# Attention in units of 256 queries, with one exponential for all four heads

**Profiler page.** One profiled execution on the slowest core, in us unless ns is written; L12 is line 12 of the kernel. 1 busy time (PEld: TensorE's weight loads), 2 busy tenths in 40 slices (PEclk: granted clock), 3 DMA queues, 4 the chain that ended last, 5 costly groups with the idle time before them and its releaser, 6 DMA issues. The chain is left out here.

```text
span 502.8 us, 9221 instructions
## 1 busy us (share of the span) xinstructions
PE 441.8 (88%) x3418; PEld 219.8 (44%) x3418; DVE 379.0 (75%) x794; ACT 306.3 (61%) x470; POOL 244.2 (49%) x342
## 2 busy tenths in 40 slices
PE   1799969999999999999678959999899989889995
PEld 1464423333333333332232526746457444447774
DVE  4948987999999999999723474777856768885665
ACT  2377736787878787777567433154542656695662
POOL 5864726324241415151734291374673233596984
PEclk9999968999999999999999988999999999899998
DMA  8946600021414050502011310000000000000112
GB/s 277 317 147 176 175 22 0 3 72 40 101 33 113 20 126 11 127 9 62 3 24 44 68 21 0 1 2 1 1 0 1 1 1 1 2 1 1 43 42 85
DMA packets 23772, 27.35 MB, mean 54 GB/s; under 512 B 7312, under 2 KB 18576, under 8 KB 23728
## 3 DMA queue, kind: packets, MB, share of 16 engines
q1 hardware_dynamic: 22624, 25.85, 18.8%
q10 hardware_dynamic: 1104, 0.92, 0.7%
HBM read 17.97 MB, written 6.55 MB: 49 GB/s over the span
## 5 line engine op out<-in xcount | busy, mean ns | idle before, releaser
L1378 DVE TENSOR_REDUCE parts<-ps 128x1 f32<-128x512 f32 (+2 forms) x288 | 178.8, 682 | 17.5 <-PE ps L779 15.7
L1085 ACT ACTIVATE probs<-ps 128x1024 f32<-128x1024 f32 (+1 forms) x192 | 144.7, 816 | 45.6 <-PE ps L804 45.2
L1259 POOL TENSOR_SCALAR_AFFINE_SELECT probs<-probs 128x512 f32<-128x512 f32 x64 | 43.5, 680 | 119.5 <-ACT probs L1085 119.4
L825 PE MATMUL ps<-probs,v_aug 128*32 128x512 f32 (+3 forms) x768 | 82.5, 502 | 3.6 <-POOL probs L1259 2.3
L1150 POOL TENSOR_TENSOR h_lo<-h,h_hi 128x512 f16<-128x512 f32 x64 | 74.6, 1194 | 10.3 <-ACT h_hi L464 8.5
L779 PE MATMUL ps<-k_st,q_st 48*128 48x128 f16 (+2 forms) x640 | 73.5, 268 | 5.4 <-DVE parts L1378 3.5
L804 PE MATMUL ps<-q_st,k_st 50*128 50x512 f16 (+3 forms) x384 | 60.4, 335 | 11.7 <-ACT probs L1085 9.9
L779 PEld LDWEIGHTS ps<-k_st,q_st 48*128 48x128 f16 x640 | 34.2, 96 | 49.9 <-DVE parts L1378 33.6
L955 ACT ACTIVATE act_out<-ps,sg_sb 128x512 f32<-128x512 f32 x32 | 22.0, 686 | 49.4 <-PE ps L666 49.4
L804 PEld LDWEIGHTS ps<-q_st,k_st 50*128 50x128 f16 x384 | 17.9, 94 | 62.9 <-ACT probs L1085 50.5
L1368 DVE SCALAR_TENSOR_TENSOR h<-ps,su_sb,act_out 128x512 f32<-128x512 f32 x32 | 23.4, 738 | 21.0 <-ACT act_out L955 20.1
(11 more groups left out here) (162 smaller groups left out, 859.4 us busy)
## 6 DMA issues: line engine op xcount, KB each, us to landing
qk_scratch<-qk SPq DMA_DIRECT2D x32, 128.0 KB
rec_b<-rec_scratch SPq DMA_DIRECT2D x32, 128.0 KB, 2.8
x<-in_x SPq DMA_DIRECT2D x4, 512.0 KB, 7.7
q_st<-qk_scratch SPq DMA_DIRECT2D x16, 128.0 KB, 2.6
k_st<-qk_scratch SPq DMA_DIRECT2D x16, 128.0 KB, 2.5
attn<-o_sb SPq DMA_DIRECT2D x32, 64.0 KB, 2.3
out_x<-x SPq DMA_DIRECT2D x3, 512.0 KB, 2.9
w12f<-in_w1t SPq DMA_DIRECT2D x1, 1024.0 KB, 11.8
```

Source lines behind the costliest of these rows:

```text
L825: last = nc.tensor.matmul(ps_o[32 * h:32 * h + 32, at:at + w], v_aug[:, tile, VW * head:VW * head + 32], probs[:, n % 3, h, 0:w], start=j ...
L1085: nc.scalar.activation(probs[:, n % 3, 2 * pair:2 * pair + 2, 0:w], ps_s[:, pair, :, 0:w], ACT.Exp, scale=0.25 / (QS * QS)).then_inc(exp_d ...
L1259: nc.gpsimd.affine_select(out=tri, in_=tri, compare_op=ALU.is_ge, fill=0.0, base=0, pattern=[[0, QUAD], [1, P]], channel_multiplier=-1).th ...
L1378: nc.vector.tensor_reduce(dst, src, axis=AX_X, op=ALU.max).then_inc(max_read, 1)
```

**Starting point.**

| | before |
|---|---|
| median of 3 runs | 506.52 us (503.21 to 506.75) |
| the profiled execution | 504.51 us, span 502.8 us |
| mean granted TensorE clock | 0.973 of full speed |
| PE, VectorE, ScalarE, GpSimd busy over the span | 441.8, 379.0, 306.3, 244.2 us |

**Computes.**

```python
def _L0_attn_ref(X, Wq, bq, Wk, bk, Wv, bv, Wo, bo):
    B, S, D = X.shape                     # 2, 1024, 256
    ...
    scores = jnp.einsum('bqhd,bkhd->bhqk', Q, K)
    causal = jnp.tril(jnp.ones((S, S), bool))
    scores = jnp.where(causal[None, None], scores, -jnp.inf)
    attn = jax.nn.softmax(scores.astype(jnp.float32), axis=-1).astype(X.dtype)
    out = jnp.einsum('bhqk,bkhd->bqhd', attn, V).reshape(B, S, D)
    return out @ Wo.T + bo
...
x = L0_attn_X
x = x + _layernorm(_L0_attn_ref(_layernorm(x), ...))
x = x + _layernorm(_L0_ffn_ref(_layernorm(x), ...))
x = x + _layernorm(_L1_attn_ref(_layernorm(x), ...))
x = x + _layernorm(_L1_ffn_ref(_layernorm(x), ...))
```

**Patch.** A unit is now a tile of 128 keys against up to 256 queries and holds all four heads in one slot of two banks, so that one exponential covers it; there are 20 units in a quad instead of 12. The buffers of probabilities become six of half the size instead of three. The lag of the products becomes four units, the lead of the maxima six pieces instead of eight, and the order string is a new one in which S stands for the scores of all four heads. The output bank is still copied twice per quad, after the units in `ENDS`.

```diff
-        probs = sb(ph, "probs", [P, 3, QUAD, CH], F32)
+        QC, NPROBS = CH // 2, 6
+        CQ = S // QC
+        probs = sb(ph, "probs", [P, NPROBS, QUAD, QC], F32)
...
-        UNITS = [(c, j) for c in range(CB) for j in range(TC * (c + 1))]
+        UNITS = [(c, j) for c in range(CQ) for j in range(QC // P * (c + 1))]
         NU = len(UNITS)
-        DIAGS = [u for u, (c, j) in enumerate(UNITS) if j >= TC * c]
+        DIAGS = [u for u, (c, j) in enumerate(UNITS) if j >= QC // P * c]
+        ENDS = [u for u, (c, j) in enumerate(UNITS) if c % 2 and j == QC // P * (c + 1) - 1]
...
-        ROUND = "SSPVSPVSPSSPVSPSVPSSPVSPSVPSSPVPSSPVPSSPVSPSPVSPSVPSSV"
+        ROUND = "PVPSSVPSPSVPVPSSVPVSPSVSPVSPVVSPSVPSVSPVSPVSPVVSSPVPVSPVVS"
-        LEAD = 8
-        LAG = 2
-        MAX_AT = 9
+        LEAD = 6
+        LAG = 4
+        MAX_AT = 16
+        SPLIT_AT = min(u for u in DIAGS if u >= MAX_AT)
...
+        def scores_at(u, slot):
+            w = width(u)[1]
+            return ps_s[:, slot, :, 0:2 * w].rearrange("p h (a n) -> p a h n", a=2)
...
-        EARLY_TURN = LAST + 10
+        EARLY_TURN = LAST + 17
...
-                def scores(i, u, pair):
+                def scores(i, u):
...
-                    n = 2 * (i * NU + u) + pair
+                    n = i * NU + u
                     if n >= 2:
                         pe.wait_ge(exp_done, n - 1)
-                    for h in range(2):
-                        rows = slice(h * HALF, h * HALF + ROWS)
-                        last = nc.tensor.matmul(ps_s[:, pair, h, 0:w], k_st[i % NST][rows, pair, j * P:(j + 1) * P],
-                                                q_st[i % NST][rows, pair, first:first + w], start=True, stop=True)
+                    to = scores_at(u, n % 2)
+                    for pair in range(2):
+                        for h in range(2):
+                            rows = slice(h * HALF, h * HALF + ROWS)
+                            last = nc.tensor.matmul(to[:, pair, h, :], k_st[i % NST][rows, pair, j * P:(j + 1) * P],
+                                                    q_st[i % NST][rows, pair, first:first + w], start=True, stop=True)
...
-                    if j == 0 and i * CB + c >= 1:
-                        pe.wait_ge(o_copied, i * CB + c)
-                    at = first - CH * c
+                    if j == 0 and c % 2 == 0 and n:
+                        pe.wait_ge(o_copied, i * CB + c // 2)
+                    at = first - CH * (c // 2)
...
-                        if n >= 3:
-                            act.wait_ge(pv_done, n - 2)
-                        for pair in range(2):
-                            act.wait_ge(scores_made, 2 * n + pair + 1)
-                            nc.scalar.activation(probs[:, n % 3, 2 * pair:2 * pair + 2, 0:w], ps_s[:, pair, :, 0:w],
-                                                 ACT.Exp, scale=0.25 / (QS * QS)).then_inc(exp_done, 1)
+                        if n >= NPROBS:
+                            act.wait_ge(pv_done, n - NPROBS + 1)
+                        act.wait_ge(scores_made, n + 1)
+                        nc.scalar.activation(probs[:, n % NPROBS].rearrange("p (a h) n -> p a h n", a=2)[:, :, :, 0:w],
+                                             scores_at(u, n % 2), ACT.Exp, scale=0.25 / (QS * QS)).then_inc(exp_done, 1)
...
-                        if (u == TC - 1 + LAG) or (u == LAG - 1 and i):
+                        if u - LAG in ENDS or (u == LAG - 1 and i):
                             copy_out(copied)
...
-                        if u == MAX_AT and i + 1 < NQUADS:
+                        if u == SPLIT_AT and i + 1 < NQUADS:
                             split_max(i + 1)
```

More of the change, by code:

```diff
@@ L268, in sandwich @@
         assert sum(n for k in KINDS for _, _, n in k[0]) == KT * (KT + 1) // 2
-        UNITS = [(c, j) for c in range(CB) for j in range(TC * (c + 1))]
+        UNITS = [(c, j) for c in range(CQ) for j in range(QC // P * (c + 1))]
         NU = len(UNITS)
-        DIAGS = [u for u, (c, j) in enumerate(UNITS) if j >= TC * c]
+        DIAGS = [u for u, (c, j) in enumerate(UNITS) if j >= QC // P * c]
+        ENDS = [u for u, (c, j) in enumerate(UNITS) if c % 2 and j == QC // P * (c + 1) - 1]
         JOBS = [("q", 2, 3), ("v", 2, 1), ("q", 3, 0), ("q", 3, 1), ("v", 3, 0), ("q", 3, 2), ("q", 3, 3), ("v", 3, 1)]
         PIECES_AT = {job: (4 * n + 4, 4 * n + 6) for n, job in enumerate(JOBS)}
-        ROUND = "SSPVSPVSPSSPVSPSVPSSPVSPSVPSSPVPSSPVPSSPVSPSPVSPSVPSSV"
-        assert [ROUND.count(kind) for kind in "SPV"] == [2 * NU, len(PAIRS), NU]
-        LEAD = 8
-        LAG = 2
-        MAX_AT = 9
+        ROUND = "PVPSSVPSPSVPVPSSVPVSPSVSPVSPVVSPSVPSVSPVSPVSPVVSSPVPVSPVVS"
+        assert [ROUND.count(kind) for kind in "SPV"] == [NU, len(PAIRS), NU]
+        LEAD = 6
+        LAG = 4
+        MAX_AT = 16
+        SPLIT_AT = min(u for u in DIAGS if u >= MAX_AT)
         stacks_in = [sem(f"stacks_in{i}") for i in range(NST)]
@@ L312, in width @@
             c, j = UNITS[u]
-            first = max(CH * c, P * j)
-            return first, CH * (c + 1) - first
+            first = max(QC * c, P * j)
+            return first, QC * (c + 1) - first
+        def scores_at(u, slot):
+            w = width(u)[1]
+            return ps_s[:, slot, :, 0:2 * w].rearrange("p h (a n) -> p a h n", a=2)
         def max_slot(i, n):
@@ L525, in stacks @@
                     if i >= NST:
-                        sp.wait_ge(scores_made, 2 * NU * (i - NST + 1))
+                        sp.wait_ge(scores_made, NU * (i - NST + 1))
                     if i < NST:
@@ L654, in take_pair @@
                     elif pair_use[key] == 0:
-                        pe.wait_ge(exp_done, 2 * NU * NQUADS)
+                        pe.wait_ge(exp_done, NU * NQUADS)
                     return pair_of(key)
@@ L786, in turn_max @@
                                         rowmax[:, i % 2].rearrange("p h t -> p (h t)"), ident[:]).then_inc(max_turned, 1)
-                def scores(i, u, pair):
+                def scores(i, u):
                     c, j = UNITS[u]
                     first, w = width(u)
-                    if u == 0 and pair == 0:
+                    if u == 0:
                         pe.wait_ge(max_rows_in[i % 2], 32 * (i // 2 + 1))
@@ L812, in product @@
                     n = i * NU + u
-                    pe.wait_ge(exp_done, 2 * n + 2)
+                    pe.wait_ge(exp_done, n + 1)
                     if n == 0:
@@ L825, in product @@
                         last = nc.tensor.matmul(ps_o[32 * h:32 * h + 32, at:at + w],
-                                                v_aug[:, tile, VW * head:VW * head + 32], probs[:, n % 3, h, 0:w],
-                                                start=j == 0, stop=j == TC * (c + 1) - 1)
+                                                v_aug[:, tile, VW * head:VW * head + 32], probs[:, n % NPROBS, h, 0:w],
+                                                start=j == 0, stop=j == QC // P * (c + 1) - 1)
                     last.then_inc(pv_done, 1)
@@ L922, in _ @@
                         if step == "S":
-                            scores(i, *divmod(at[step], 2))
+                            scores(i, at[step])
                         elif step == "P":
@@ L1010, in copy_out @@
                     i, c = divmod(n, CB)
-                    act.wait_ge(pv_done, i * NU + (TC if c == 0 else NU))
+                    act.wait_ge(pv_done, i * NU + ENDS[c] + 1)
                     if i >= 2 and c == 0:
@@ L1256, in _ @@
                                 stage(s)
-                        pool.wait_ge(exp_done, 2 * n + 2)
-                        tri = probs[:, n % 3, :, 0:P]
+                        pool.wait_ge(exp_done, n + 1)
+                        tri = probs[:, n % NPROBS, :, 0:P]
                         nc.gpsimd.affine_select(out=tri, in_=tri, compare_op=ALU.is_ge, fill=0.0, base=0,
```

**After the run.** Faster: a run takes 1.7% less time than it did.

The changed kernel takes 498.12 us (median of 4 runs, 495.92 to 498.89) against 506.63 us before (median of 4 runs): ratio 0.9834, 95% interval 0.9804 to 0.9865.

A forecast was written before the change was run, and what follows sets the result against it. In attention it took VectorE's row maxima as the bound, with time lacking input to be won: 6 us there plus 2 us in the last quad, 506.5 - 8 = 498.5 us, range 489 to 508.

The forecast's parts named there:

- The sum: Whole kernel: 6 us from VectorE's lacking input plus 2 us in the last quad, 506.5 - 8 = 498.5 us.
- the rounds were to give 6 us: Middle of attention: half of the 12.2 us VectorE lacks input from 75 to 262 us comes back, 6 us.
- The last quad was to give 2 us: Last quad, without maxima beside it: ScalarE waits on the round trip through TensorE and mask; longer lag gives 2 us.
- the other side: TensorE stands at scores waiting for ScalarE; VectorE starves 1 us more per quad, products add as much: 516 us; slower 0.14.
- VectorE sets the round, ScalarE doesn't: Middle of attention: VectorE busy 23.16 of 25 us, ScalarE 19.37; ScalarE saves under 1 us a quad, off the path.
- the 170 ns that the prediction read from mean durations: ScalarE's exponentials: a call costs some 170 ns beyond its elements, by means of 1026 and 382 ns.
- Shorter products as the reason: TensorE in attention: matmuls of 391 ns instead of 604, so a pair of maxima waits behind a shorter block.
- The longer lag takes the mask out of TensorE's order: Attention: four units of lag with six buffers take the GpSimd mask out of TensorE's order; no separate size given.
- Room on TensorE: Extra instructions and weight loads have room, as loads for the maxima already stand 39.1 us waiting for VectorE.
- The danger named: New order lets TensorE stand at scores waiting for ScalarE; VectorE starves a further 1 us per quad; slower 0.14.

**Why the prediction was right, and which of its reasons were not.**

**The main cause.** The kernel became faster, 506.63 to 498.12 us, because in its fixed order TensorE now brings VectorE the pieces for the maxima sooner: VectorE's gaps fell from 1.50 to 0.71 us a round, which is all of the 0.80 us that a round became shorter. The last quad, in which TensorE hardly waits for masks any more (0.28 instead of 2.28 us), takes 3.6 us less. Two parts of the change are shown to be needed for this. One is the lag: with four units put back to two alone, the kernel takes 506.65 us, and nothing of the gain is left. The other is the order: with the lag of four kept and the products only issued two by two, it takes 516.09 us. They weren't tested apart from each other, since the order was written for a lag of four. Nor is a longer lag enough by itself: in the kernel before, one unit more of lag moves a product from 3.1 to 5.3 us behind the end of its exponential on average, and a round still takes 24.86 us. That the smaller units are needed too is argued, not shown. The single exponential for four heads, which the change is named for, has no measured part in it: with two exponentials per unit the kernel takes 498.44 us.

**The sum.** It said 8 us, 498.5 us in all; the medians differ by 8.5 us. Of its two terms the rounds were to give 6 us, by half of the 12.2 us in which VectorE lacked input, and gave 4.6 us in the six rounds behind the first (24.62 to 23.82 us each as a rule). For these six rounds the half was right: 9.1 of the 12.2 us lay in them, and 4.3 us are left. The term was too large because it counted the first round, which held the other 3.1 us and gave nothing; it took 0.5 us more, at a mean granted clock of 0.70 of full speed (0.75 before), and why its gaps stayed (4.2 us after) wasn't followed up. The last quad was to give 2 us and gave 3.6 us. So both terms were mis-sized, in opposite directions, and that their sum held is in part luck. In the profiled executions they make 8.2 us; 2.0 us more ahead of the second round and 0.6 us less behind attention leave 6.8 us between these two. The price of the other side, 516 us, doesn't follow from its own terms: twice 1 us in each of seven rounds on top of 506.5 us gives 520.5 us.

**VectorE sets the round, ScalarE doesn't: right.** With two exponentials per unit, 20 calls more, ScalarE is busy about 1 us more in a round and the round grows by 0.24 us. An extra call so cost some 50 ns and not the 170 ns that the prediction read from mean durations; consecutive exponentials overlap: in the changed kernel two take 1.94 us together where one alone takes 1.02 us. The Trainium skill, ScalarE: Activation LUTs, What ACT_TABLE_LOAD costs, says that back-to-back activations overlap by about 93 ns; the trace agrees, with 2 x 1.02 - 1.94 = 0.10 us.

**Shorter products as the reason: right about the gaps before, not enough by themselves.** The prediction put the gain in the rounds down first to matmuls of 391 instead of 604 ns in front of the pieces for the maxima. In the kernel before, each of the three larger gaps of a round does lie behind a product of 0.85 to 1.07 us: at one of them two pairs of pieces start 1.57 us apart, while VectorE takes 1.29 us for a pair, and after the change they start 1.11 us apart there. But the same short products with a lag of two give a round of 24.85 us, no better than before, and TensorE then stands at masks, for which it didn't wait before; products cut in two in the kernel before, with the old order and lag, give 25.90 us and a kernel of 514.50 us. Short products help only where the lag and the order let them.

**The longer lag takes the mask out of TensorE's order: right for the last quad; in the rounds there was none to take out.** In the rounds of the kernel before, TensorE waits for no mask; in its last quad it waits for two, 1.25 and 1.03 us, and after the change for one, 0.28 us. In the rounds the lag of four keeps such waits from coming up with the smaller units: at lag two, where a product starts only 1.9 us after its exponential on average, TensorE stands at masks for 3.5 us over six rounds, and a gap of 0.49 us follows in five of them; at lag four it stands at none there. For the last quad, which has no maxima beside it, a lag of three is nearly enough: the last stretch is 36.21, 32.63 and 31.98 us at lags of two, three and four, and in the kernel before a lag of three brings it from 35.58 to 33.76 us. In the rounds three isn't enough, 24.83 us, though it puts the products as far behind their exponentials as before, 3.1 us on average. The reason is another one: there one product waits 0.81 us for the copy of the output, VectorE idles for 0.83 us, and to move that product alone only moved the wait (25.16 us). The Trainium skill, PSUM — Partial Sum Buffer, Engine vs sequencer instructions, says that matmuls start and complete in program order; this trace agrees, as the scores and pieces behind the waiting product all came after it.

**Room on TensorE: right, but it is nearly used up.** The shorter units made it busier, 24.45 instead of 23.44 of 25 us, and the round still fell. The danger named, an order in which TensorE stands where VectorE needs it, is real: issuing the products two by two costs 2.3 us a round.

**What stays open.** Which share of the gain is the smaller units' own. Whether units of 512 queries with an order fitted to a longer lag would do as well wasn't tried: with lag three and the old order a round of the kernel before stays at 24.86 us. Neither was the number of buffers changed without the lag, nor an order fitted to a lag of two or three.

**What to carry to other kernels.**

When one engine feeds several others in a fixed order, read its feeding of the bounding engine gap by gap, and for each gap look for the instruction ahead of it that was long, or that waited and for whom; here 0.8 us a round lay in three gaps. The distance between producer and consumer and the order string are one choice: either of them changed alone gave back the whole gain or more (506.65 and 516.09 us against 498.12). Fewer calls on an engine with room to spare (here ScalarE, busy 19.4 of 25 us) gained nothing here, even if they are the most visible part of the change.

**What the runs showed of the hardware.**

GpSimd slowed down beside VectorE. The subtraction that splits the row maxima (32 x 128) takes 0.42 us in seven of its eight executions and 2.44 us in the eighth, in both kernels; in the eighth it starts while VectorE compares weights with two wide operands in on-chip memory, and ends some 0.3 us behind that comparison. After:

```profile
239.79 2.35 DVE L1412 SCALAR_TENSOR_TENSOR w<-w12f,thr,below 128x2048 f16<-128x2048 f32 x1
239.99 2.44 POOL L1254 TENSOR_TENSOR max_hl<-max_scaled,max_hl 32x128 f16<-32x128 f32 x1
```

This stands at the start of the last stretch, and the last quad's scores need these maxima: in the kernel before, TensorE's loads for them wait 0.6 us for the transfer that brings them, after the change no such wait is listed. What the slow subtraction costs the kernel wasn't measured. The Trainium skill, GPSIMD Engine Reference, Specifications, says that the two engines share their memory interfaces and contend when VectorE has two inputs in that memory; the trace agrees, with 2.44 against 0.42 us.
